# Ten own experts by float32r one-hot products, sums read in 2 KB runs, and the first sum folded into x by itself

## The chip, the cores and the metric

The kernel runs on one core of a Trainium2 chip. The metric is the device time of one execution in microseconds (us).

## The reference

A transformer layer on 4 sequences of 256 tokens with 256 features: modulated attention, then a mixture of 64 experts, of which each token takes 8. What matters here is the second half:

```python
xe = jnp.zeros((E, C, H), x.dtype).at[flat_e, pos].set(x_rep, mode='drop')   # E=64, C=128, H=256
gu = jnp.einsum('ech,ehf->ecf', xe, gate_up_proj)
g, u = jnp.split(gu, 2, axis=-1)
h = jax.nn.silu(g) * u
ye = jnp.einsum('eci,eih->ech', h, down_proj)
...
y = jnp.sum(y_flat.reshape(-1, K, H) * topw.reshape(-1, K)[..., None], axis=1)   # K=8
...
x = x + gb * _L0_ffn_ref(h, ...)
```

## The kernel before

Attention and routing fill the first part; the tokens' rows are scattered to 64 x 128 slots in DRAM. Then the experts run one by one in a pipeline: SyncE loads the 128 rows of an expert's slots, TensorE transposes them and does the two products in fp32, ScalarE and VectorE the activation, and VectorE writes the expert's gated output into a ring of 16 buffers. GpSimd adds the outputs of experts 0 to 54 to their tokens by indirect DMA, into three sums in DRAM in turn, so that each add waits for the one three before it. The last nine experts are own experts: VectorE compares the token of each slot with all 1024 token numbers, which gives a one-hot matrix of 128 x 1024, the output is split in three bf16 parts, and TensorE multiplies them into PSUM after the last expert (line 1325). SyncE then reads the three sums back in four loads each (line 491), VectorE adds them, multiplies by the gate gb, adds x, and the four batches are stored as they get ready. Each sum is read once its last add has landed, in the order of the last adds.

Of the kernel before, what the change touches and what calls it, by code (L numbers as in the profile page):

```python
# [12 lines left out]
def adaln_moe_program(nc, x, wqkvT, bias, woT, routerT, gate_up, down, cond, wmod,  # L13
                      rope, consts, token_ids, token_row, out):
    FP32, BF16, FP16 = mybir.dt.float32, mybir.dt.bfloat16, mybir.dt.float16
    I32, U32 = mybir.dt.int32, mybir.dt.uint32
# [4 lines left out]
    P = 128  # L21
# [13 lines left out]
    NPICK = 9  # L35
    ADDED = E - NPICK
# [17 lines left out]
    with ctx:  # L54
# [6 lines left out]

        arena = sb("arena", [P, E * EW])
# [236 lines left out]
        v_gate = sem("own_gate_ready")  # L299
        a_high = sem("own_high_ready")  # L300
        a_mid = sem("own_mid_ready")
# [11 lines left out]
        part = arena[:, 0:NACC * B * TPB * H].rearrange("p (a b t h) -> p a b t h", a=NACC, b=B, t=TPB)  # L313

        late = region(arena, NACC * B * TPB * H, EARLY * EW)
        token_sb = late([TOK], FP16)
        picked = late([NPICK, TOK], BF16)
        token_f = late([NPICK])
        own_ye = late([NPICK, H])
        own_gate = late([NPICK])  # L320
        own_high = late([NPICK, H], BF16)
        own_mid = late([NPICK, H], BF16)
        own_low = late([NPICK, H], BF16)

        def sum_of(e):

            return e % NACC

        fold_order = sorted(range(NACC), key=lambda a: max(e for e in range(ADDED) if sum_of(e) == a))
# [5 lines left out]

        def adds_before(e, a):
            return sum(1 for n in range(e) if sum_of(n) == a)
# [63 lines left out]
        def _(sp):  # L401
# [82 lines left out]
            sp.dma_start(token_sb, token_row.broadcast_to([P, TOK])).then_inc(s_tr, 16)  # L484
# [3 lines left out]
            for a in fold_order:  # L488
                sp.wait_ge(added[a], 16 * adds_before(ADDED, a))
                for b in range(B):  # L490
                    sp.dma_start(part[:, a, b, :, :],
                                 sums[a][b * S:(b + 1) * S, :].rearrange("(t p) h -> p t h", p=P)
                                 ).then_inc(sum_ld[a][b], 16)
# [7 lines left out]
        def _(pool):  # L501
# [129 lines left out]
            def add_expert(e):  # L631
                a = sum_of(e)
                pool.wait_ge(v_ye, e + 1)
                where = bass.IndirectOffsetOnAxis(ap=meta[:, 2, e:e + 1].bitcast(U32), axis=0)
                if adds_before(e, a):
                    pool.wait_ge(added[a], 16 * adds_before(e, a))
                    pool.indirect_dma_start(sums[a], where, ye_ring[e % RING], None,  # L637
                                            compute_op=ALU.add).then_inc(added[a], 16)
                else:
                    pool.indirect_dma_start(sums[a], where, ye_ring[e % RING], None).then_inc(added[a], 16)  # L640

            for e in range(ADDED):
                add_expert(e)
# [3 lines left out]
        def _(act):  # L647
# [225 lines left out]
            for j in range(GRP):  # L873
                expert_steps(0, j, True, False)
            with act.Fori(1, E // GRP - 1) as i:
                for j in range(GRP):
                    expert_steps(i, j, False, False)

            def high_of_own(e):
                n, q = e - ADDED, e % GRP  # L880
                act.wait_ge(p_ye, e + 1)
                act.wait_ge(v_gate, n + 1)
                nc.scalar.activation(own_high[:, n, :], bank[6 + q % 2][:, 0:H], ACT.Copy,
                                     scale=own_gate[:, n:n + 1]).then_inc(a_high, 1)

            def mid_of_own(e):
                n = e - ADDED
                act.wait_ge(v_ye, e + 1)
                nc.scalar.activation(own_mid[:, n, :], own_ye[:, n, :], ACT.Copy).then_inc(a_mid, 1)

            for s in range(E - GRP, E + 4):
                if s < E + 3:
                    expert_steps(s // GRP, s % GRP, False, s >= E)
                if ADDED <= s - 3 < E:
                    high_of_own(s - 3)
                if ADDED <= s - 4 < E:
                    mid_of_own(s - 4)
# [3 lines left out]
        def _(pe):  # L901
# [410 lines left out]
            pe.wait_ge(v_pick, NPICK)  # L1312
            pe.wait_ge(a_xeT, E)
            pe.wait_ge(v_hid, E)
            for b in range(B):
                if b == B - 1:
                    pe.wait_ge(a_hidT, E)
                for t in range(TPB):
                    dst = late_bank(b, t)
                    of = b * S + t * P  # L1320
                    for n in range(NPICK):
                        if (b, t) == (0, 0):
                            pe.wait_ge(v_low, n + 1)
                        for y in (own_high, own_mid, own_low):
                            last = mm(dst, picked[:, n, of:of + P], y[:, n, :], start=n == 0 and y is own_high,  # L1325
                                      stop=b < B - 1 and n == NPICK - 1 and y is own_low)
                if b == B - 1:
                    for a in fold_order[1:]:
                        pe.wait_ge(sum_ld[a][b], 16)
                        for t in range(TPB):  # L1330
                            last = mm(late_bank(b, t), ident, part[:, a, b, t, :], start=False, stop=a == fold_order[-1])
                last.then_inc(p_late, 1)
# [3 lines left out]
        def _(dve):  # L1336
# [300 lines left out]
            def expert_steps(s):  # L1637
                j, first, last_ = s % GRP, s < GRP, s >= E
                own = s - 3 >= ADDED
# [14 lines left out]
                if not (first and j < 3) and not own:  # L1654
                    q = (j - 3) % GRP
                    dve.wait_ge(p_ye, s - 2)
                    dve.wait_ge(a_w, s - 2)
                    if s - 3 >= RING:
                        a = sum_of(s - 3 - RING)
                        dve.wait_ge(added[a], 16 * adds_before(s - 3 - RING + 1, a))  # L1660
                    V.tensor_scalar(ye_ring[(s - 3) % RING], bank[6 + q % 2][:, 0:H], gatew[:, q:q + 1],
                                    meta[:, 1, s - 3:s - 2],
                                    ALU.mult, ALU.mult).then_inc(v_ye, 1)

            def pick_tokens(e):
                n, j = e - ADDED, e % GRP
                dve.wait_ge(xe_ld[j], 16 * (e // GRP) + 16)
                if n == 0:
                    dve.wait_ge(s_tr, 16)
                link(V.tensor_copy(token_f[:, n:n + 1], xe[:, j, H + 2:H + 3].bitcast(I32)))  # L1670
                V.tensor_scalar(picked[:, n, :], token_sb, token_f[:, n:n + 1], None, ALU.is_equal).then_inc(v_pick, 1)

            def gate_of_own(e):
                n, q = e - ADDED, e % GRP
                dve.wait_ge(a_w, e + 1)
                V.tensor_tensor(own_gate[:, n:n + 1], gatew[:, q:q + 1], meta[:, 1, e:e + 1], ALU.mult).then_inc(v_gate, 1)

            def rest_of_high(e):
                n, q = e - ADDED, e % GRP
                dve.wait_ge(a_high, n + 1)  # L1680
                V.scalar_tensor_tensor(own_ye[:, n, :], bank[6 + q % 2][:, 0:H], own_gate[:, n:n + 1], own_high[:, n, :],
                                       ALU.mult, ALU.subtract).then_inc(v_ye, 1)

            def rest_of_mid(e):
                n = e - ADDED
                dve.wait_ge(a_mid, n + 1)
                V.tensor_tensor(own_low[:, n, :], own_ye[:, n, :], own_mid[:, n, :], ALU.subtract).then_inc(v_low, 1)


            def add_sum(b, a):  # L1690

                dve.wait_ge(sum_ld[a][b], 16)
                return V.tensor_tensor(part[:, whole, b, :, :], part[:, whole, b, :, :], part[:, a, b, :, :], ALU.add)
# [6 lines left out]

            def gated(b):

                s0 = part[:, whole, b, :, :]
                ts = slice(TPB * b, TPB * b + TPB)
                link(V.tensor_tensor(s0, s0, gbB[:, b:b + 1, :].broadcast_to([P, TPB, H]), ALU.mult))
                return V.tensor_tensor(x_sb[:, ts, :], x_sb[:, ts, :], s0, ALU.add)

            for s in range(E + 4):
                if s < E and s % RING == 0:
                    clear()  # L1710
                if s < E + 3:
                    expert_steps(s)
                if ADDED <= s - 1 < E:
                    gate_of_own(s - 1)
                if ADDED <= s - 3 < E:
                    rest_of_high(s - 3)
                if ADDED <= s - 4 < E:
                    rest_of_mid(s - 4)
                if ADDED <= s + 5 < E:
                    pick_tokens(s + 5)  # L1720

            def gated_late():

                dve.wait_ge(p_late, B)
                for t in range(TPB):
                    link(V.tensor_tensor(part[:, whole, B - 1, t, :], late_bank(B - 1, t), gbB[:, B - 1, :], ALU.mult))
# [66 lines left out]
```

## Time and profile before

| | |
|---|---|
| time before, median of 3 | 304.27 us (301.85 to 310.39) |
| the profiled execution's own time | 306.05 us |
| its span in the trace | 304.2 us |
| mean granted clock of TensorE | 0.971 |
| TensorE matmul busy | 277.5 us (91% of the span) |
| VectorE busy | 202.6 us (67%) |
| ScalarE busy | 158.4 us (52%) |
| GpSimd busy | 157.2 us (52%) |

Busy shares are means over stages with different limits. Times in the rows are microseconds from the start of the span; the mean of one instruction is in ns. An arrow behind an idle time names what ended it.

### The profile page before, as it was taken

To read this page: it belongs to the slowest core of one execution; us is meant where nothing else is said; L and a number is where in the kernel's file an instruction comes from. 1 tells how busy PE (TensorE), PEld (TensorE's weight loads), DVE (VectorE), ACT (ScalarE), POOL (GpSimd) and SP (SyncE) were. 2 spreads that over 40 slices of the span, in tenths; PEclk is the share of its full clock that TensorE was granted. 3 is DMA by queue.
4 is the path that set the end of the run, shared out by engine and by line. 5 is a ranking of instruction groups with operands and counts; after the bars stand their busy time and mean duration, and the time that the engine had idled before them with its cause. 6 is when DMAs were issued, how large, how long until landed. Compare 5 with 4: busy or idle time off the path is not lost.

```text
span 304.2 us, 7008 instructions
## 1 busy us (share of the span) xinstructions
PE 277.5 (91%) x2094; PEld 204.4 (67%) x2094; DVE 202.6 (67%) x627; ACT 158.4 (52%) x462; POOL 157.2 (52%) x154
## 2 busy tenths in 40 slices
PE   7999999998999899779796789999999999999990
PEld 3567477566766567557532468888888887778880
DVE  4398786878788967882442257777677789980186
ACT  4438188535864487354613356666666665870000
POOL 1820000002556445677477767777877778888200
PEclk9999999999999999997867999999999999999997
DMA  7890299999999999998393659999898899666964
GB/s 219 260 332 10 54 333 333 342 382 289 254 235 312 289 231 291 296 346 229 111 337 125 171 158 251 186 203 162 157 159 176 156 153 152 70 70 71 228 223 138
DMA packets 63657, 64.61 MB, mean 212 GB/s; under 512 B 5069, under 2 KB 60562, under 8 KB 63632
## 3 DMA queue, kind: packets, MB, share of 16 engines
q1 hardware_dynamic: 52928, 49.07, 58.4%
q0 software_dynamic: 10704, 15.24, 26.1%
q8 instruction: 12, 0.20, 0.3%
q14 instruction: 13, 0.11, 0.1%
HBM read 35.93 MB, written 28.84 MB: 213 GB/s over the span
## 4 chain that ended last, share of the span: by engine, by line
PE 54%; DVE 17%; DMA 8%; issue 7%; ACT 7%; POOL 4%; SPq 1%; ACTq 0%; DVEq 0%; POOLq 0%
PE bank L1280 11%; PE bank L1294 7%; POOL slot_rows L612 4%; PE bank L953 4%; PE bank L1271 4%; DMA sum<-stage 3%; DVE rmax L1430 3%; PE bank L1059 3%; PE bank L965 2%; PE bank L1288 2%; PE bank L1029 2%; PE bank L1027 2%; DMA arena<-sum 2%; PE bank L1013 2%; ACT arena L684 2%
## 5 line engine op out<-in xcount | busy, mean ns | idle before, releaser
L603 POOL DMA_INDIRECT slot_rows<-stage x48 | 47.4, 987 | 32.9 <-PE bank L984 5.6
L1280 PE MATMUL bank<-arena,stage 128*128 (+1 forms) x256 | 53.1, 329 | 0.0
L637 POOL DMA_INDIRECT sum<-kz,stage x26 | 40.1, 1543 | 10.1 <-issue 5.4
L1280 PEld LDWEIGHTS bank<-arena,stage 128*128 128x128 f32 x256 | 40.2, 190 | 0.9 <-issue 0.2
L1294 PE MATMUL bank<-arena,stage 96*128 (+1 forms) x128 | 40.2, 396 | 0.0
L854 ACT ACTIVATE stage<-bank 128x256 f32<-128x256 f32 x64 | 24.5, 383 | 22.5 <-PE bank L1271 22.0
L1430 DVE TENSOR_REDUCE rmax<-bank 128x2 f32<-128x512 f32 (+1 forms) x48 | 30.6, 684 | 3.7 <-PE bank L984 3.2
L1651 DVE SCALAR_TENSOR_TENSOR stage<-stage,bank 128x96 f32<-128x96 f32 x64 | 16.2, 253 | 22.1 <-ACT stage L864 20.8
L637 POOL DMA_INDIRECT sum<-stage x17 | 26.3, 1546 | 7.1 <-issue 3.3
L592 POOL COPY stage<-slot_idx 128x16 uint32<-128x16 uint32 x2 | 0.4, 198 | 56.0 <-DVE slot_idx L1529 56.0
L1271 PE MATMUL bank<-cst,stage 128*128 128x128 f32 x128 | 25.2, 277 | 2.8 <-DMA stage<-slot_rows 2.6
L1271 PEld LDWEIGHTS bank<-cst,stage 128*128 128x128 f32 x128 | 17.0, 141 | 12.5 <-DMA stage<-slot_rows 4.3
L953 PE MATMUL bank<-arena 128*128 128x512 f32 (+1 forms) x64 | 24.8, 510 | 0.5 <-ACT arena L667 0.4
L861 ACT ACTIVATE stage<-bank 128x96 f32<-128x96 f32 x64 | 16.1, 251 | 17.0 <-PE bank L1280 16.1
L1325 PE MATMUL bank<-arena 128*128 128x256 bf16 x216 | 23.7, 271 | 0.0
L1325 PEld LDWEIGHTS bank<-arena 128*128 128x128 bf16 x216 | 20.9, 97 | 2.8
L684 ACT ACTIVATE arena<-bank 128x512 f32<-128x512 f32 x36 | 20.0, 599 | 3.2 <-PE bank L1029 2.7
L1294 PEld LDWEIGHTS bank<-arena,stage 96*128 96x128 f32 x128 | 19.1, 189 | 3.7 <-ACT stage L871 0.3
L906 PE MATMUL bank<-onesb 128*128 128x512 bf16 x49 | 17.0, 514 | 2.4 <-DVE slot_idx L1529 1.3
L1027 PE MATMUL bank<-arena,kz 128*128 128x256 f16 (+1 forms) x96 | 18.4, 246 | 0.0
L1029 PE MATMUL bank<-stage 128*128 128x256 bf16 (+1 forms) x96 | 18.4, 246 | 0.0
L1288 PE MATMUL bank<-cst,stage 128*96 128x128 f32 x64 | 17.7, 276 | 0.7 <-DVE stage L1652 0.5
(209 smaller groups left out, 596.9 us busy)
## 6 DMA issues: line engine op xcount, KB each, us to landing
slot_rows<-zero_row SPq DMA_DIRECT2D x8, 1040.0 KB, 12.5
stage<-slot_rows SPq DMA_DIRECT2D x64, 130.0 KB, 3.4
arena<-in_gate_up SPq DMA_DIRECT2D x10, 768.0 KB, 14.9
arena<-in_down SPq DMA_DIRECT2D x5, 768.0 KB, 15.7
sum<-zero_row SPq DMA_DIRECT2D x3, 1152.0 KB, 12.4
arena<-sum SPq DMA_DIRECT2D x12, 256.0 KB, 5.8
arena<-in_gate_up SPq DMA_DIRECT2D x2, 864.0 KB
arena<-in_wmod SPq DMA_DIRECT2D x1, 1024.0 KB, 6.5
```

Of the source, the lines that this page charges most:

```text
L603: pool.indirect_dma_start(slot_rows, bass.IndirectOffsetOnAxis(ap=idx[:, t, k:k + 1], axis=0), src[:, t, :], None, bounds_check=last_slot, ...
L637: pool.indirect_dma_start(sums[a], where, ye_ring[e % RING], None, compute_op=ALU.add).then_inc(added[a], 16)
L684: nc.scalar.activation(dst, bank[4 + n % 3][:, :], ACT.Exp, scale=SCALE).then_inc(a_exp, 1)
L854: nc.scalar.activation(xeT[:, j % 2, :], bank[j % 2][:, 0:HC * CAP], ACT.Copy).then_inc(a_xeT, 1)
L953: mm(dst, h1T[:, k, t * P:(t + 1) * P], wqkv_sb[:, k, c0:c1], start=k == 0, stop=False)
L1027: mm(view[:, i, :], kz[:, h, kt * P:(kt + 1) * P], qT[:, h // 2, kt * P:S], start=False, stop=False, skip_group_check=True)
L1029: last = mm(view[:, i, :], pickb[:, h, :], negT[:, kt * P:S], start=False, stop=i == len(heads) - 1, skip_group_check=True)
L1271: last = nc.tensor.transpose(dst, xe[:, j, k * P:(k + 1) * P], ident)
L1280: last = mm(bank[2 + q % 2][:, 0:GU + 1], xeT[:, q % 2, k * CAP:(k + 1) * CAP], expert_w[:, s - 1, k * (GU + 1):(k + 1) * (GU + 1)], start ...
L1294: mm(bank[6 + q % 2][:, 0:H], hidT[:, q % 2, :], expert_w[0:I, s - 3, HC * (GU + 1):EW], start=True, stop=True).then_inc(p_ye, 1)
L1325: last = mm(dst, picked[:, n, of:of + P], y[:, n, :], start=n == 0 and y is own_high, stop=b < B - 1 and n == NPICK - 1 and y is own_low)
L1430: V.tensor_reduce(rmax[:, qt, h0:h0 + 2 * nh - 1:2], src, AX.X, ALU.max).then_inc(v_max, 1)
```

## The change

Ten experts are own ones in place of nine: eight spread over the run (8, 15, 22, ... 57) and the last two. GpSimd adds the other 54, the ring and the three sums going by their position among these. An own expert's gated output is first written like any other's, then VectorE cuts its low 12 bits off by a bitwise AND, ScalarE copies that as the high part and VectorE subtracts it to give the low part, both float32r. The one-hot matrix is float32r too, and for a spread expert it is compared in four quarters, in different steps of the loop. After the last expert, TensorE takes two products (high and low) for each own expert and each 128 tokens, in place of three in bf16; batches 0 and 1 go expert by expert. The token numbers are permuted so that a load of a sum reads two neighbouring rows (2 KB) in each partition. The row of token numbers is loaded behind the slots of expert 12 in place of 47. At the end the first sum (with the products of batches 0 and 1 added) is multiplied by the gate and added to x by itself, for the batches in the order 2, 3, 0, 1; then, batch by batch, the two other sums (with the products of batches 2 and 3) are added together, gated and added to x. TensorE no longer adds any sum for batch 3.

```diff
-    NPICK = 9
-    ADDED = E - NPICK
+    SPREAD = tuple(range(8, 58, 7))
+    OWN = SPREAD + tuple(range(E - 2, E))
+    ADDED = tuple(e for e in range(E) if e not in OWN)
+    NADD = len(ADDED)
+    NPICK = len(OWN)
+    NSPREAD = len(SPREAD)
+    QUARTER = TOK // 4
+    LOW_BITS = 12
+    CLOSING = 2
...
-        late = region(arena, NACC * B * TPB * H, EARLY * EW)
+        late = region(arena, 0, E * EW)
         token_sb = late([TOK], FP16)
-        picked = late([NPICK, TOK], BF16)
-        token_f = late([NPICK])
-        own_ye = late([NPICK, H])
-        own_gate = late([NPICK])
-        own_high = late([NPICK, H], BF16)
-        own_mid = late([NPICK, H], BF16)
-        own_low = late([NPICK, H], BF16)
-        def sum_of(e):
-            return e % NACC
-        fold_order = sorted(range(NACC), key=lambda a: max(e for e in range(ADDED) if sum_of(e) == a))
+        own_ye = late([3, H])
+        own_cut = late([3, H])
+        own_at = TOK // 2 + 6 * H
+        late = region(arena, own_at + NPICK * (TOK + 2 * H), E * EW)
+        part = late([NACC, B, TPB, H])
+        token_f = rden[:, 0, :]
+        mask = rden[:, 1, 0:1].bitcast(I32)
+        own = [nc.alloc_sbuf_tensor_at(f"own{n}", [P, TOK + 2 * H], FP32R, offset=arena_at + 4 * (own_at + n * (TOK + 2 * H)))
+               for n in range(NPICK)]
+        def picked(n, c0, c1):
+            return own[n][:, c0:c1]
+        def own_high(n):
+            return own[n][:, TOK:TOK + H]
+        def own_low(n):
+            return own[n][:, TOK + H:TOK + 2 * H]
+        def sum_of(i):
+            left = NADD - 1 - i
+            return i % NACC if left >= CLOSING else NACC - 1 - left % (NACC - 1)
+        def adds_before(i, a):
+            return sum(1 for n in range(i) if sum_of(n) == a)
+        fold_order = sorted(range(NACC), key=lambda a: max(i for i in range(NADD) if sum_of(i) == a))
...
-            sp.dma_start(token_sb, token_row.broadcast_to([P, TOK])).then_inc(s_tr, 16)
+                if e == 12:
+                    sp.dma_start(token_sb, token_row.broadcast_to([P, TOK])).then_inc(s_tr, 16)
...
-                                 sums[a][b * S:(b + 1) * S, :].rearrange("(t p) h -> p t h", p=P)
+                                 sums[a][0:TOK, :].rearrange("(p n) h -> p n h", p=P)[:, TPB * b:TPB * b + TPB, :]
...
+            def add_expert(i, e):
+                a = sum_of(i)
                 pool.wait_ge(v_ye, e + 1)
                 where = bass.IndirectOffsetOnAxis(ap=meta[:, 2, e:e + 1].bitcast(U32), axis=0)
+                if adds_before(i, a):
+                    pool.wait_ge(added[a], 16 * adds_before(i, a))
+                    pool.indirect_dma_start(sums[a], where, ye_ring[i % RING], None,
                                             compute_op=ALU.add).then_inc(added[a], 16)
                 else:
+                    pool.indirect_dma_start(sums[a], where, ye_ring[i % RING], None).then_inc(added[a], 16)
+            for i, e in enumerate(ADDED):
+                add_expert(i, e)
...
+            def high_of_own(n):
+                act.wait_ge(v_cut, n + 1)
+                nc.scalar.activation(own_high(n), own_cut[:, n % 3, :], ACT.Copy).then_inc(a_high, 1)
+            for s in range(E + 3):
+                expert_steps(s // GRP, s % GRP, s < GRP, s >= E)
+                if s - 5 in SPREAD:
+                    high_of_own(SPREAD.index(s - 5))
+            for n in range(NSPREAD, NPICK):
+                high_of_own(n)
...
-            pe.wait_ge(v_pick, NPICK)
+            def late_products(b, n, ready=True):
+                if not ready:
+                    pe.wait_ge(v_pick, 4 * n + 4)
+                    pe.wait_ge(a_high, n + 1)
+                    pe.wait_ge(v_low, n + 1)
+                for t in range(TPB):
+                    of = b * S + t * P
+                    fresh = n == 0 and (t == 0 or b == B - 1)
+                    mm(late_bank(b, t), picked(n, of, of + P), own_high(n), start=fresh, stop=False,
+                       skip_group_check=True)
+                    last = mm(late_bank(b, t), picked(n, of, of + P), own_low(n), start=False,
+                              stop=n == NPICK - 1, skip_group_check=True)
+                return last
             pe.wait_ge(a_xeT, E)
             pe.wait_ge(v_hid, E)
-            for b in range(B):
-                if b == B - 1:
-                    pe.wait_ge(a_hidT, E)
-                for t in range(TPB):
-                    dst = late_bank(b, t)
-                    of = b * S + t * P
-                    for n in range(NPICK):
-                        if (b, t) == (0, 0):
-                            pe.wait_ge(v_low, n + 1)
-                        for y in (own_high, own_mid, own_low):
-                            last = mm(dst, picked[:, n, of:of + P], y[:, n, :], start=n == 0 and y is own_high,
-                                      stop=b < B - 1 and n == NPICK - 1 and y is own_low)
-                if b == B - 1:
-                    for a in fold_order[1:]:
-                        pe.wait_ge(sum_ld[a][b], 16)
-                        for t in range(TPB):
-                            last = mm(late_bank(b, t), ident, part[:, a, b, t, :], start=False, stop=a == fold_order[-1])
+            for n in range(NSPREAD):
+                late_products(0, n, False)
+                late_products(1, n)
+            for n in range(NSPREAD, NPICK):
+                last = late_products(0, n, False)
+            last.then_inc(p_late, 1)
+            pe.wait_ge(a_hidT, E)
+            for n in range(NSPREAD, NPICK):
+                last = late_products(1, n)
+            last.then_inc(p_late, 1)
+            for b in range(2, B):
+                for n in range(NPICK):
+                    last = late_products(b, n)
                 last.then_inc(p_late, 1)
...
+                if not (first and j < 3):
+                    e, q = s - 3, (j - 3) % GRP
+                    dve.wait_ge(p_ye, e + 1)
+                    dve.wait_ge(a_w, e + 1)
+                    if e in OWN:
+                        dst = own_ye[:, OWN.index(e) % 3, :]
+                    else:
+                        i = ADDED.index(e)
+                        dst = ye_ring[i % RING]
+                        if i >= RING:
+                            a = sum_of(i - RING)
+                            dve.wait_ge(added[a], 16 * adds_before(i - RING + 1, a))
+                    V.tensor_scalar(dst, bank[6 + q % 2][:, 0:H], gatew[:, q:q + 1], meta[:, 1, e:e + 1],
                                     ALU.mult, ALU.mult).then_inc(v_ye, 1)
...
+            def token_of_slot(n):
+                e = OWN[n]
                 if n == 0:
                     dve.wait_ge(s_tr, 16)
+                dve.wait_ge(v_meta, e + 1)
+                link(V.tensor_copy(token_f[:, n:n + 1], meta[:, 2, e:e + 1].bitcast(I32)))
+            def pick_tokens(n, c0, c1):
+                V.tensor_scalar(picked(n, c0, c1), token_sb[:, c0:c1], token_f[:, n:n + 1], None,
+                                ALU.is_equal).then_inc(v_pick, (c1 - c0) // QUARTER)
+            def cut_of_own(n):
+                dve.wait_ge(v_ye, OWN[n] + 1)
+                if n >= 3:
+                    dve.wait_ge(a_high, n - 2)
+                V.tensor_tensor(own_cut[:, n % 3, :].bitcast(I32), own_ye[:, n % 3, :].bitcast(I32),
+                                mask.broadcast_to([P, H]), ALU.bitwise_and).then_inc(v_cut, 1)
+            def low_of_own(n):
+                dve.wait_ge(v_cut, n + 1)
+                V.tensor_tensor(own_low(n), own_ye[:, n % 3, :], own_cut[:, n % 3, :],
+                                ALU.subtract).then_inc(v_low, 1)
+            link(V.memset(mask, -(1 << LOW_BITS)))
+            for s in range(E + 3):
+                if s < E and s % RING == 0:
+                    clear()
+                expert_steps(s)
+                for n, e in enumerate(SPREAD):
+                    if s == e + 1:
+                        token_of_slot(n)
+                        pick_tokens(n, 0, QUARTER)
+                    elif s == e + 2:
+                        pick_tokens(n, QUARTER, 2 * QUARTER)
+                    elif s == e + 4:
+                        cut_of_own(n)
+                    elif s == e + 5:
+                        low_of_own(n)
+                    elif s == e + 6:
+                        pick_tokens(n, 2 * QUARTER, 3 * QUARTER)
+                    elif s == e + 7:
+                        pick_tokens(n, 3 * QUARTER, TOK)
+            for n in range(NSPREAD, NPICK):
+                cut_of_own(n)
+                token_of_slot(n)
+                low_of_own(n)
+                pick_tokens(n, 0, TOK)
...
+            def out_rows(b):
+                return x_sb[:, TPB * b:TPB * b + TPB, :]
             def gated(b):
                 s0 = part[:, whole, b, :, :]
                 link(V.tensor_tensor(s0, s0, gbB[:, b:b + 1, :].broadcast_to([P, TPB, H]), ALU.mult))
+                return V.tensor_tensor(out_rows(b), out_rows(b), s0, ALU.add)
+            def first_sum(b):
                 dve.wait_ge(sum_ld[whole][b], 16)
                 if b < 2:
                     link(add_late(b))
+                link(gated(b))
+            def other_sums(b):
+                s1 = part[:, fold_order[1], b, :, :]
+                dve.wait_ge(sum_ld[fold_order[1]][b], 16)
+                dve.wait_ge(p_late, b + 1)
+                if b >= 2:
+                    for t in range(TPB):
+                        link(V.tensor_tensor(s1[:, t, :], s1[:, t, :], late_bank(b, t), ALU.add))
+                dve.wait_ge(sum_ld[fold_order[2]][b], 16)
+                link(V.tensor_tensor(s1, s1, part[:, fold_order[2], b, :, :], ALU.add))
+                link(V.tensor_tensor(s1, s1, gbB[:, b:b + 1, :].broadcast_to([P, TPB, H]), ALU.mult))
+                V.tensor_tensor(out_rows(b), out_rows(b), s1, ALU.add).then_inc(v_out, 1)
+            for b in (2, 3, 0, 1):
+                first_sum(b)
+            for b in range(B):
+                other_sums(b)
...
-    token_ids = (r[:, None] + P * np.arange(B * S // P + 1)[None, :]).astype(np.int32)
+    tiles = B * S // P
+    token_ids = np.concatenate([tiles * r[:, None] + np.arange(tiles)[None, :], B * S + r[:, None]], 1).astype(np.int32)
...
-        "token_row": np.arange(B * S).astype(np.float16)[None, :],
+        "token_row": token_ids[:, 0:tiles].T.reshape(1, -1).astype(np.float16),
```

## Rows read from the trace of the kernel before

**Rows 1.** The timeline of the end: start us, us, engine, line, operation, idle before.
```profile
279.95 1.54 POOL L637 DMA_INDIRECT sum<-kz,stage  x1 [0.30 <-issue]
281.81 8.56 SPq L491 DMA_DIRECT2D arena<-sum  x12
286.00 1.43 DVE L1698 TENSOR_TENSOR arena<-arena,bank 128x512 f32<-128x512 f32 x2 [12.74 <-DMA arena<-sum]
...
300.97 0.69 DVE L1728 TENSOR_TENSOR x_sb<-x_sb,arena 128x512 f32<-128x512 f32 x1
```

**Rows 2.** Busy time of each engine in a stretch of the expert loop.
```profile
core 0: us, PE busy (x) PEld busy (x) DVE busy (x) ACT busy (x) POOL busy (x), PEclk, DMA share, GB/s
200.00:220.00 20.00, 19.80 (x120) 16.86 (x120) 14.11 (x53) 12.82 (x55) 15.92 (x12) 1.00 0.93 168
```

**Rows 3.** Groups of instructions from 255 us to the end.
```profile
L1325 PE MATMUL bank<-arena 128*128 128x256 bf16 x216 | 23.7, 271 | 0.0
...
L1687 DVE TENSOR_TENSOR arena<-arena 128x256 bf16<-128x256 f32 x9 | 3.8, 421 | 0.2 <-ACT arena L889 0.2
...
L1693 DVE TENSOR_TENSOR arena<-arena 128x512 f32<-128x512 f32 x6 | 4.1, 690 | 0.2
```

More of the change, by code:

```diff
@@ L15, in adaln_moe_program @@
     FP32, BF16, FP16 = mybir.dt.float32, mybir.dt.bfloat16, mybir.dt.float16
-    I32, U32 = mybir.dt.int32, mybir.dt.uint32
+    I32, U32, FP32R = mybir.dt.int32, mybir.dt.uint32, mybir.dt.float32r
     ACT, ALU, AX = mybir.ActivationFunctionType, mybir.AluOpType, mybir.AxisListType
@@ L59, in sem @@
             return ctx.enter_context(nc.semaphore(name))
+        arena_at = (nc.sbuf_base + 31) // 32 * 32
         arena = sb("arena", [P, E * EW])
@@ L298, in adaln_moe_program @@
         v_pick = sem("tokens_of_slots_compared")
-        v_gate = sem("own_gate_ready")
+        v_cut = sem("own_output_cut")
         a_high = sem("own_high_ready")
-        a_mid = sem("own_mid_ready")
         v_low = sem("own_low_ready")
@@ L310, in adaln_moe_program @@
         groups = [[par + 8 * half + 2 * i for i in range(4)] for par in range(2) for half in range(2)]
-        part = arena[:, 0:NACC * B * TPB * H].rearrange("p (a b t h) -> p a b t h", a=NACC, b=B, t=TPB)
-        late = region(arena, NACC * B * TPB * H, EARLY * EW)
+        late = region(arena, 0, E * EW)
         token_sb = late([TOK], FP16)
-        picked = late([NPICK, TOK], BF16)
-        token_f = late([NPICK])
-        own_ye = late([NPICK, H])
-        own_gate = late([NPICK])
-        own_high = late([NPICK, H], BF16)
-        own_mid = late([NPICK, H], BF16)
-        own_low = late([NPICK, H], BF16)
-        def sum_of(e):
-            return e % NACC
-        fold_order = sorted(range(NACC), key=lambda a: max(e for e in range(ADDED) if sum_of(e) == a))
+        own_ye = late([3, H])
[19 more added lines that the diff above has]
+        fold_order = sorted(range(NACC), key=lambda a: max(i for i in range(NADD) if sum_of(i) == a))
         whole = fold_order[0]
@@ L334, in late_bank @@
             return bank[b + t][:, 0:H] if b == B - 1 else bank[b][:, t * H:(t + 1) * H]
-        def adds_before(e, a):
-            return sum(1 for n in range(e) if sum_of(n) == a)
         ALL = range(TPB)
@@ L488, in _ @@
             for a in fold_order:
-                sp.wait_ge(added[a], 16 * adds_before(ADDED, a))
+                sp.wait_ge(added[a], 16 * adds_before(NADD, a))
                 for b in range(B):
                     sp.dma_start(part[:, a, b, :, :],
-                                 sums[a][b * S:(b + 1) * S, :].rearrange("(t p) h -> p t h", p=P)
+                                 sums[a][0:TOK, :].rearrange("(p n) h -> p n h", p=P)[:, TPB * b:TPB * b + TPB, :]
                                  ).then_inc(sum_ld[a][b], 16)
@@ L629, in _ @@
                 scatter_last(1, k, g_last[k])
-            def add_expert(e):
-                a = sum_of(e)
+            def add_expert(i, e):
+                a = sum_of(i)
                 pool.wait_ge(v_ye, e + 1)
                 where = bass.IndirectOffsetOnAxis(ap=meta[:, 2, e:e + 1].bitcast(U32), axis=0)
-                if adds_before(e, a):
-                    pool.wait_ge(added[a], 16 * adds_before(e, a))
-                    pool.indirect_dma_start(sums[a], where, ye_ring[e % RING], None,
+                if adds_before(i, a):
+                    pool.wait_ge(added[a], 16 * adds_before(i, a))
+                    pool.indirect_dma_start(sums[a], where, ye_ring[i % RING], None,
                                             compute_op=ALU.add).then_inc(added[a], 16)
                 else:
-                    pool.indirect_dma_start(sums[a], where, ye_ring[e % RING], None).then_inc(added[a], 16)
-            for e in range(ADDED):
-                add_expert(e)
+                    pool.indirect_dma_start(sums[a], where, ye_ring[i % RING], None).then_inc(added[a], 16)
+            for i, e in enumerate(ADDED):
+                add_expert(i, e)
         @block.scalar
@@ L871, in expert_steps @@
                     nc.scalar.activation(hidT[:, q % 2, :], bank[4 + q % 2][0:I, 0:CAP], ACT.Copy).then_inc(a_hidT, 1)
[L873 to L897, printed above, removed]
+            def high_of_own(n):
[7 more added lines that the diff above has]
+                high_of_own(n)
         @block.tensor
@@ L1638, in expert_steps @@
                 j, first, last_ = s % GRP, s < GRP, s >= E
-                own = s - 3 >= ADDED
                 if not last_:
@@ L1653, in expert_steps @@
                                            ALU.mult, ALU.mult).then_inc(v_hid, 1)
[L1654 to L1662, printed above, removed]
+                if not (first and j < 3):
[11 more added lines that the diff above has]
+                    V.tensor_scalar(dst, bank[6 + q % 2][:, 0:H], gatew[:, q:q + 1], meta[:, 1, e:e + 1],
@@ L1663, in expert_steps @@
                                     ALU.mult, ALU.mult).then_inc(v_ye, 1)
-            def pick_tokens(e):
-                n, j = e - ADDED, e % GRP
-                dve.wait_ge(xe_ld[j], 16 * (e // GRP) + 16)
+            def token_of_slot(n):
+                e = OWN[n]
                 if n == 0:
                     dve.wait_ge(s_tr, 16)
-                link(V.tensor_copy(token_f[:, n:n + 1], xe[:, j, H + 2:H + 3].bitcast(I32)))
-                V.tensor_scalar(picked[:, n, :], token_sb, token_f[:, n:n + 1], None, ALU.is_equal).then_inc(v_pick, 1)
@@ L1673, in gate_of_own @@
[L1673 to L1693, printed above, removed]
+                dve.wait_ge(v_meta, e + 1)
+                link(V.tensor_copy(token_f[:, n:n + 1], meta[:, 2, e:e + 1].bitcast(I32)))
@@ L1699, in add_late @@
                                        bank[b][:, :].rearrange("p (t h) -> p t h", t=TPB), ALU.add)
+            def out_rows(b):
+                return x_sb[:, TPB * b:TPB * b + TPB, :]
             def gated(b):
                 s0 = part[:, whole, b, :, :]
-                ts = slice(TPB * b, TPB * b + TPB)
                 link(V.tensor_tensor(s0, s0, gbB[:, b:b + 1, :].broadcast_to([P, TPB, H]), ALU.mult))
[L1706 to L1726, printed above, removed]
-                ts = slice(TPB * (B - 1), TPB * B)
-                return V.tensor_tensor(x_sb[:, ts, :], x_sb[:, ts, :], part[:, whole, B - 1, :, :], ALU.add)
-            for b in range(B):
+                return V.tensor_tensor(out_rows(b), out_rows(b), s0, ALU.add)
+            def first_sum(b):
                 dve.wait_ge(sum_ld[whole][b], 16)
@@ L1733, in _ @@
                     link(add_late(b))
-            link(gated(B - 1))
-            for b in range(B - 1):
-                link(add_sum(b, fold_order[1]))
-            link(add_late(B - 2))
-            for b in range(B - 1):
-                link(add_sum(b, fold_order[2]))
-                gated(b).then_inc(v_out, 1)
-            gated_late().then_inc(v_out, 1)
+                link(gated(b))
[14 more added lines that the diff above has]
+                other_sums(b)
 def kernel(**inputs):
```

## The prediction

> The end is set by a chain: GpSimd's adds, the loads of the three sums, VectorE's folding, a store. GpSimd is behind the experts in the second half of the loop and issues an add every 1.84 us (1.54 and 0.30 idle); SyncE's first load of a sum goes at 281.81 [rows 1].
>
> 54 adds in place of 55 save 1.84 us. About 1 us is given back, by my estimate, because GpSimd, still hungry for outputs early on, must pass over expert 8. The spread work on VectorE, about 2 us for an own expert, mostly fits: it is busy 14.11 of 20 us in the loop [rows 2]. So the loads start near 281.
>
> TensorE's late products go from 216 at 23.7/216 = 0.11 us to 160; at the same rate they take 17.6 us, and TensorE leaves the end. No row prices float32r.
>
> The first loads of a sum reached VectorE 4.2 us after issue began [rows 1]; in 2 KB runs I take 3.7 us for the batch 2 load, so VectorE starts near 284.7. Before, its folding ran from 286.00 to 301.66, with a wait in it. Now it does more: ten operations for the first sum and twelve for the others at 0.69 us [rows 3] and 0.03 between, and four of half the width at 0.42 [rows 3], 17.5 us together, without a wait: 302.2. The last store takes what it took, 304.2 - 301.66 = 2.5: 304.7 in the span. What the earlier loads give, the additional folding takes back.
>
> The strongest way to the other side: float32r products at four times the bf16 rate, 160 x 0.44 = 70 us from 271, so that the last batch's are done only at 341, for about 347 us. Were GpSimd relieved more than I think, by some 5 us, it would end near 299.
>
> I predict 304.5 us, with a range of 297.5 to 311. Faster by over 2%: 0.23; within 2%: 0.54; slower by over 2%: 0.23.

## The result

The change made the kernel slower by a little over one per cent, within the 2 per cent that the forecast called no change.

| | before | after |
|---|---|---|
| median of the timed runs | 304.81 us (10 runs, 301.85 to 310.39) | 309.01 us (10 runs, 305.99 to 310.91) |
| ratio to before, 95% interval | | 1.0137 [1.0085, 1.0189] |
| the profiled execution's own time | 306.05 us | 306.69 us |
| its span in the trace | 304.2 us | 304.9 us |
| GpSimd's first add, in the span | 177.62 us | 175.84 us |
| from there to the first load of a sum | 104.19 us | 102.53 us |
| from there to the end | 22.39 us | 26.53 us |

Each ratio here and below sets the fast runs of a kernel (those within 1.5 per cent of its fastest) against those of the kernel before that ran beside it, so it need not be the quotient of two medians.

The two spans hide the loss: the profiled execution of after was one of its shorter ones, and it reached its first add 1.78 us earlier, ahead of the own experts, the adds and the loads that the change touches. Behind the first add, after gains 1.66 us up to the loads and loses 4.14 us behind them, 2.5 us net.

The timeline of after, from the last add on (start us, us, engine, line, operation, idle before; TensorE's rows are left out of this and the following timelines), answers to [rows 1]:

```profile
278.29 1.54 POOL L656 DMA_INDIRECT sum<-kz,stage  x1 [0.30 <-issue]
278.37 8.87 SPq L510 DMA_DIRECT2D arena<-sum  x12
...
284.86 0.69 DVE L1741 TENSOR_TENSOR arena<-arena,gbB 128x512 f32<-128x512 f32 x1 [14.34 <-DMA arena<-sum]
285.58 0.69 DVE L1742 TENSOR_TENSOR x_sb<-x_sb,arena 128x512 f32<-128x512 f32 x1
...
292.19 0.69 DVE L1760 TENSOR_TENSOR arena<-arena 128x512 f32<-128x512 f32 x1
...
301.62 0.69 DVE L1762 TENSOR_TENSOR x_sb<-x_sb,arena 128x512 f32<-128x512 f32 x1
```

The first load goes right behind the issue of the last add, as before; the loads begin at 278.37 in place of 281.81, and yet VectorE ends at 302.31, where it ended at 301.66. It starts 6.49 us behind the first load (284.86, waiting for the load of batch 2) and then no row of it names a wait. By 292.19 it comes to the second and third sum, whose last load had been issued by 287.24: it waits for neither. In the kernel before, the first operation that needs all four loads of the first sum came 7.71 us behind the first load, after a wait:

```profile
289.52 0.69 DVE L1705 TENSOR_TENSOR arena<-arena,gbB 128x512 f32<-128x512 f32 x1 [2.10 <-DMA arena<-sum]
```

A stretch of the expert loop, by engine, as in [rows 2], and TensorE's late products of the page, as in [rows 3]:

```profile
200.00:220.00 20.00, 19.80 (x122) 17.03 (x122) 17.91 (x68) 13.15 (x57) 16.66 (x11) 1.00 0.94 164
```
```profile
L1324 PE MATMUL bank<-own 128*128 128x256 f32 x80 | 19.4, 285 | 0.0
L1326 PE MATMUL bank<-own 128*128 128x256 f32 x80 | 19.2, 283 | 0.0
```

VectorE (third pair of numbers) is busy 17.91 us of 20 in place of 14.11, and TensorE gets through as many instructions as before (122 against 120). The late products begin 0.12 us after one another, so 160 take 19 us. Both lines' busy times overlap each other. They end at 286.07, before VectorE adds the first of them (batch 0's, at 287.84) and ten microseconds before it asks for batch 2's (296.30).

The groups of instructions of after from 284 to 303 us:

```profile
L1741 DVE TENSOR_TENSOR arena<-arena,gbB 128x512 f32<-128x512 f32 x4 | 2.8, 692 | 14.5 <-DMA arena<-sum 14.3
...
L1762 DVE TENSOR_TENSOR x_sb<-x_sb,arena 128x512 f32<-128x512 f32 x4 | 2.8, 692 | 0.1
L1761 DVE TENSOR_TENSOR arena<-arena,gbB 128x512 f32<-128x512 f32 x4 | 2.8, 692 | 0.1
L1760 DVE TENSOR_TENSOR arena<-arena 128x512 f32<-128x512 f32 x4 | 2.8, 691 | 0.1
...
L1758 DVE TENSOR_TENSOR arena<-arena,bank 128x256 f32<-128x256 f32 x4 | 1.7, 416 | 0.1
```

Gating occurs twice for each batch now, at lines 1741 and 1761, and so does the addition to x.

### The profile page after: what moved, and what is told of

It is laid out like the page before. It is cut to its first block, busy times and chain, and to the rows that moved or that the text cites. A ratio compares the mean times of both kernels' runs of the same rounds, so it can differ in the third digit from the quotient of the medians.

```text
span 304.9 us, 6786 instructions
## 1 busy us (share of the span) xinstructions
PE 264.2 (87%) x2030; PEld 198.3 (65%) x2030; DVE 215.3 (71%) x662; ACT 154.2 (51%) x454; POOL 158.0 (52%) x153
## 4 chain that ended last, share of the span: by engine, by line
PE 53%; DVE 15%; issue 9%; DMA 8%; ACT 7%; POOL 6%; SPq 1%; ACTq 0%; DVEq 0%; POOLq 0%
PE bank L1284 11%; PE bank L1298 8%; PE bank L957 4%; PE bank L1275 4%; POOL slot_rows L631 4%; DVE rmax L1443 3%; PE bank L969 2%; DMA arena<-sum 2%; PE bank L1033 2%; PE bank L1031 2%; PE bank L1292 2%; PE bank L1063 2%; DMA arena<-in_wmod 2%; PE bank L1017 2%; ACT arena L703 2%
## 5 line engine op out<-in xcount | busy, mean ns | idle before, releaser
L656 POOL DMA_INDIRECT sum<-kz,stage x25 | 39.2, 1569 | 10.9 <-issue 5.7
L1298 PE MATMUL bank<-arena,stage 96*128 (+1 forms) x128 | 39.1, 387 | 0.0
L656 POOL DMA_INDIRECT sum<-stage x17 | 27.0, 1585 | 6.6 <-issue 4.2
L957 PE MATMUL bank<-arena 128*128 128x512 f32 (+1 forms) x64 | 25.6, 524 | 0.5 <-ACT arena L686 0.4
L1324 PE MATMUL bank<-own 128*128 128x256 f32 x80 | 19.4, 285 | 0.0
L1326 PE MATMUL bank<-own 128*128 128x256 f32 x80 | 19.2, 283 | 0.0
L631 POOL DMA_INDIRECT slot_rows<-rows,slot_idx x16 | 15.6, 974 | 4.9 <-issue 4.9
L1292 PE MATMUL bank<-cst,stage 128*96 128x128 f32 x64 | 17.5, 274 | 0.4 <-DVE stage L1664 0.4
```

The lines of the kernel that those rows point to most:

```text
L631: pool.indirect_dma_start(slot_rows, bass.IndirectOffsetOnAxis(ap=slots_of(B - 1)[:, t, k:k + 1], axis=0), rows_of(B - 1)[:, t, :], None, ...
L656: pool.indirect_dma_start(sums[a], where, ye_ring[i % RING], None, compute_op=ALU.add).then_inc(added[a], 16)
L957: mm(dst, h1T[:, k, t * P:(t + 1) * P], wqkv_sb[:, k, c0:c1], start=k == 0, stop=False)
L1298: mm(bank[6 + q % 2][:, 0:H], hidT[:, q % 2, :], expert_w[0:I, s - 3, HC * (GU + 1):EW], start=True, stop=True).then_inc(p_ye, 1)
```

## The experiments

The theory: the loss is VectorE's longer fold at the end. Rivals: VectorE's work for the own experts, now spread over the loop; the loads in longer runs; the permuted rows. In every experiment the stretch that counts is the one from the first load of a sum to the end (26.5 us in after, 22.4 before).

**The old fold in the changed kernel.**

```diff
-            for b in (2, 3, 0, 1):
-                first_sum(b)
-            for b in range(B):
-                other_sums(b)
+            for b in range(B):
+                dve.wait_ge(sum_ld[whole][b], 16)
+                if b < 2:
+                    link(add_late(b))
+            link(gated(B - 1))
...
+            gated_late().then_inc(v_out, 1)
```

(The diff is shortened. TensorE adds the second and third sum of batch 3 to its late bank again, as in the kernel before.)

> The changed kernel with the fold of the kernel before: the three sums are added into one, gated once, and TensorE adds the second and third sum of batch 3; the own experts, the 54 adds and the 2 KB loads stay as changed. My theory, that the change lost its time in VectorE's fold (17.45 us without a gap, gating twice): VectorE has about 3.5 us less to do, the stretch from the first load of a sum to the end falls from 26.5 to about 22 us, and the time falls by about 4 us, to about 305 (ratio to before 0.99 to 1.00). The rival, that VectorE's work inside the loop or something ahead of the loads made it slow: the stretch may shrink, but the time stays 1 per cent or more above before.

Measured: 304.46 us, ratio to before 0.9985 [0.9934, 1.0035]. The timeline of its end:

```profile
281.64 8.92 SPq L510 DMA_DIRECT2D arena<-sum  x12
...
286.62 1.41 DVE L1738 TENSOR_TENSOR arena<-arena,bank 128x512 f32<-128x512 f32 x2 [12.34 <-DMA arena<-sum]
289.35 0.69 DVE L1747 TENSOR_TENSOR arena<-arena,gbB 128x512 f32<-128x512 f32 x1 [1.32 <-DMA arena<-sum]
...
300.78 0.69 DVE L1758 TENSOR_TENSOR x_sb<-x_sb,arena 128x512 f32<-128x512 f32 x1
```

VectorE comes later out of its wait for the first sum (7.71 us behind the first load, at 289.35) and is done earlier all the same: 19.83 us behind the first load in place of 23.94. The end comes 22.46 us behind the first load. The loss is gone with the fold, and the rival that the loop made it falls: the loop is the changed one here.

**The first sum in the order of its loads.**

```diff
-            for b in (2, 3, 0, 1):
+            for b in range(B):
                 first_sum(b)
```

> The changed kernel with the first sum taken for batches 0, 1, 2, 3 in place of 2, 3, 0, 1. If VectorE's chain sets the end from its first operation on, that begins when the load of batch 0 lands, some 4.2 us after the first load's start in place of 6.5, and the end comes up to 2.3 us earlier: 24.2 to 25 us from the first load to the end in place of 26.5. The rival, that the loads of the second and third sum set the end: VectorE waits for them after its earlier start, and the stretch stays at 26.5.

Measured: 306.32 us, 1.0064 [1.0018, 1.0110]. The timeline:

```profile
278.31 8.86 SPq L510 DMA_DIRECT2D arena<-sum  x12
...
283.46 0.69 DVE L1732 TENSOR_TENSOR arena<-arena,bank 128x512 f32<-128x512 f32 x1 [13.00 <-DMA arena<-sum]
284.18 0.69 DVE L1741 TENSOR_TENSOR arena<-arena,gbB 128x512 f32<-128x512 f32 x1
...
300.14 0.69 DVE L1762 TENSOR_TENSOR x_sb<-x_sb,arena 128x512 f32<-128x512 f32 x1
```

VectorE starts 5.15 us behind the first load, 1.3 us earlier than in after, the whole chain moves with it without a gap, and the end comes at 25.09 us. That is the lower part of what was expected, since batch 0's load took 5.15 us and not 4.2. The loads of the other two sums do not hold it: that rival falls.

**The loads in 1 KB runs in the changed kernel.**

```diff
-                                 sums[a][0:TOK, :].rearrange("(p n) h -> p n h", p=P)[:, TPB * b:TPB * b + TPB, :]
+                                 sums[a][b * S:(b + 1) * S, :].rearrange("(t p) h -> p t h", p=P)
```

(and the token numbers in their old order)

> The changed kernel with the loads of the sums in 1 KB runs and the token numbers as before. If the longer runs shorten the loads: VectorE's first operation comes about 1 us later than 6.5 us after the first load's start, and the end as much later (27.5 us in place of 26.5). The rival, that the loads move the same bytes at the same rate: no difference over 0.5 us. If the permuted rows slow the adds, the time falls instead.

Measured: 308.09 us, 1.0079 [1.0041, 1.0118], an interval that overlaps that of after. VectorE starts 6.91 us behind the first load (281.91 to 288.82) and the end comes at 26.89 us:

```profile
281.91 8.54 SPq L510 DMA_DIRECT2D arena<-sum  x12
...
288.82 0.69 DVE L1741 TENSOR_TENSOR arena<-arena,gbB 128x512 f32<-128x512 f32 x1 [15.14 <-DMA arena<-sum]
...
305.52 0.69 DVE L1762 TENSOR_TENSOR x_sb<-x_sb,arena 128x512 f32<-128x512 f32 x1
```

In the trace the longer runs are worth 0.4 us at the most. The ratio came out rather below that of after, so the 2 KB loads were also tried alone (below).

**The own experts and the 54 adds alone:** the old fold and the 1 KB loads together, that is, the two edits above in one kernel.

> The changed own experts and the 54 adds alone: fold and 1 KB loads as in the kernel before. My theory: from GpSimd's first add to the first load of a sum 102.5 us, as in the changed kernel, against 104.2 before; from there to the end about 22.4 as before; the time 1.5 to 2 us below before (ratio 0.994). The rival, that VectorE's spread work costs the loop more than it saves: 104 us or more in the first stretch, and a ratio of 1.005 or more.

Measured: 303.42 us, 0.9912 [0.9869, 0.9954], faster than before, by somewhat more than expected. Its profiled execution took 305.18 us, one of its longer ones, so the argument rests on the ratio; in that execution 101.99 us passed from the first add to the first load and 22.30 us from there to the end, near the 102.5 and 22.4 that were expected. By the ratios, the new fold costs 1.0079/0.9912 = 1.017 with 1 KB loads and 1.0137/0.9985 = 1.015 with 2 KB, about 5 us each time.

**The 2 KB loads alone in the kernel before.**

```diff
-                                 sums[a][b * S:(b + 1) * S, :].rearrange("(t p) h -> p t h", p=P)
+                                 sums[a][0:TOK, :].rearrange("(p n) h -> p n h", p=P)[:, TPB * b:TPB * b + TPB, :]
```

(and the token numbers permuted)

> The kernel before with the 2 KB loads and the permuted token numbers alone. By the stretches of the traces so far (22.3 us from the first load to the end with 1 KB runs, 22.5 with 2 KB, both with the old fold) the longer runs are worth nothing: the time stays within 0.4 per cent of before. The rival, read from the timed runs (0.9985 with 2 KB against 0.9912 with 1 KB, both with the old fold): the permuted rows cost about 2 us somewhere, and the ratio is 1.005 to 1.01; then the trace should show which stretch is longer.

Measured: 304.60 us, 1.0008 [0.9964, 1.0052]. The timeline:

```profile
278.11 8.48 SPq L491 DMA_DIRECT2D arena<-sum  x12
...
285.52 0.69 DVE L1705 TENSOR_TENSOR arena<-arena,gbB 128x512 f32<-128x512 f32 x1 [1.60 <-DMA arena<-sum]
...
296.96 0.69 DVE L1728 TENSOR_TENSOR x_sb<-x_sb,arena 128x512 f32<-128x512 f32 x1
```

The gating of batch 3, the first operation that needs all four loads of the first sum, comes 7.41 us behind the first load, where it came 7.71 us behind it; the span ends at 300.2, 22.1 us behind the first load. In this kernel the longer runs are worth nothing that the times show, in either direction; the interval leaves room for something over 1 us. The first add started at 175.38 here, so the 55 adds of this kernel took 102.73 us up to the loads, 1.5 us less than the 55 of the other trace.

## Why the forecast of no change held within 2 per cent, and where it was 4 us short

The forecast was 304.5 us, with an even balance: earlier loads of the sums against a longer fold. The kernel took 309.01 us, 1.4 per cent more than before. The main cause is the new fold of the three sums on VectorE. With the old fold put back and all else as changed, the kernel took 304.46 us (0.9985 of before), and the stretch from the first load of a sum to the end fell from 26.53 to 22.46 us. With the loads of the sums in 1 KB runs, as in the kernel before, the new fold made about the same difference: 308.09 us, and 303.42 us with the old fold. That the time stayed within 2 per cent is the width of that band, 6 us, and not the balance, which did not hold. (The span of 304.7 that the sum gave is 0.5 us above that of before, so the sum stands for a time of about 304.8.)

- *The end is set by GpSimd's adds, the loads, VectorE's fold and a store.* Held. In the changed kernel VectorE runs from 284.86 to 302.31 us without a wait for data, and the span ends 2.6 us later with the last store.
- *The fold takes 17.5 us.* Held: 302.31 - 284.86 = 17.45. In the old fold the three sums of batches 0 to 2 are added before one gating, and only batch 3 is gated twice; 18 operations of full width and 2 of half width do it, and TensorE adds two sums for batch 3. The new fold gates and adds to x twice for each batch and leaves TensorE out: 22 and 4. At 0.72 and 0.44 us from one to the next that is 3.8 us more. The old fold also began sooner, with batch 0, and lost some of this lead to a wait: with it put back VectorE began 4.98 us behind the first load, waited 1.32 us for the rest of the first sum and was done after 19.83 us, against 23.94 us with the new fold.
- *VectorE's first operation comes 3.7 us behind the first load, with batch 2's load.* This is the step that failed: it came 6.49 us behind it. The 4.2 us that were read off the kernel before were those of batch 0's load, and the new fold begins with batch 2. In the kernel before, VectorE had all four loads only 7.71 us behind the first (the gating at 289.52, after a wait of 2.10 us), so the row that would have warned was there. The missing 2.8 us are the whole difference between the forecast stretch from the first load to the end (281 to 304.7, that is 23.7 us) and the measured one of 26.53. With the first sum taken in the order of its loads, VectorE began after 5.15 us, the stretch was 25.09 us and the kernel took 306.32 us (1.0064).
- *Loads of the sums in 2 KB runs, in place of 1 KB, are 0.5 us shorter.* Nearly, but it did not reach the time. With 2 KB in place of 1 KB, VectorE's first operation came 0.4 us sooner in the changed kernel (6.49 against 6.91 us behind the first load), and in the kernel before the gating came 0.3 us sooner (7.41 against 7.71). Alone in the kernel before they gave a time of 1.0008 [0.9964, 1.0052]. By the Trainium skill (DMA: Bandwidth & Descriptors, Specifications) line rate wants transfers of at least 512 bytes; both 1 KB and 2 KB lie above that, and this case's runs agree, in that the doubling alone gave no gain in the time.
- *One add fewer saves 1.84 us, of which 1 us is given back because GpSimd must pass over an early expert.* Compatible with the traces: from the first add to the first load, the 54 adds took 102.53 us in the changed kernel, and 102.54, 102.63 and 102.94 with the old fold, with the batches in order and with 1 KB loads; the 55 adds took 104.19 and, with 2 KB loads alone, 102.73. That is 0.8 us between the means, with 1.5 us between the two executions with 55, so the size is rough.
- *VectorE's work for the own experts, spread over the loop, mostly fits.* Held: VectorE's busy time in 20 us rose from 14.11 to 17.91 us and TensorE did as many instructions (120 and 122). With the own experts and the 54 adds alone, the kernel was faster than before (303.42 us, 0.9912 [0.9869, 0.9954]).
- *TensorE's products for the own experts, behind the last expert, leave the end.* Held. They were issued every 0.12 us against 0.11 in bf16 and ended at 286.07; VectorE adds the first of them at 287.84 and those of batch 2 at 296.30, without a wait. The danger that was named, a float32r product at four times the bf16 price, did not come.

So the sentence that earlier loads pay for the added folding is where the sum fell: by the means of the traces the loads began 0.8 us earlier behind the first add, and the stretch behind it grew by 4.1 us, where the forecast had 1.3 (23.7 against 22.39). The lower mean granted clock of TensorE (0.955, before 0.971) does not explain the loss: from 175 to 290 us it was 1.00, the 2.4 GHz level, in both traces, and only from 290 to 304 us was it lower, 0.55 against 0.87; by then TensorE had done its last product in the changed kernel, at 286.07.

What stays open is the rest. The two traces explain 2.5 us (1.66 gained, 4.14 lost), or 3.3 us with the mean gain of 0.8, while the medians differ by 4.2 us with an interval of 2.6 to 5.8. The changed kernel's profiled execution, at 306.69 us, lay 2.3 us below its median and had a short first part (175.84 us to the first add, against 177.62); across the traces this part ran from 175.4 to 179.1 us with no order by kernel. A cost of the 2 KB loads or the permuted rows in the changed kernel is not ruled out either: the kernel with 2 KB had the larger ratio with the new fold (1.0137 against 1.0079) and with the old one (0.9985 against 0.9912), but the intervals overlap each time, and from the first add to the end the traces of these pairs differ by 0.8 us and less, one way and the other. Whether the last 0.9 to 1.7 us belongs to the change could not be told.

## What to carry to other kernels

When a sum arrives in pieces by DMA, read for each piece when it lands, and start with the piece that lands first; a duration taken from the row of the first piece does not hold for the third. Folding a partial result into the output early only pays if the engine would otherwise wait: here the old fold waited only 1.3 to 2.2 us between the pieces, and the new one added 3.8 us of operations to a chain without slack. Compare spans by stretches that start at a common event, since the part ahead of the change moved by up to 3.7 us between executions, about as much as the change cost.

## What the runs showed of the hardware

A float32r product of 128x128 by 128x256 was issued every 0.12 us, nearly the 0.11 us of bf16, though its weight load took 0.19 us where the bf16 one took 0.10; the weight loads too began 0.12 us apart and overlapped the products before.

```profile
285.67 0.28 PE L1324 MATMUL bank<-own 128*128 128x256 f32 x1
285.79 0.28 PE L1326 MATMUL bank<-own 128*128 128x256 f32 x1
```

These last two products for the own experts in the changed kernel start 0.12 us apart, while each is shown with 0.28 us: the distance of starts is the cost, not the duration.
